# Last mixer step: the product of ones with the beta sum moved behind the states' addition, and the gated y moved ahead of that product's use

### What does this kernel compute?

```python
# x: 2048 tokens x 512; scan over 32 heads of 64, so 16 pairs of heads
zxbca = h @ W_in.T                                   # h: layer norm of x, modulated
states = states * dec + xt[..., None] * bt[:, :, None, :]
yt = einsum('bhpn,bhn->bhp', states, ct) + xt * D
y = y * silu(z_t)                                    # the gated y
mu = y.mean(-1, keepdims=True); var = y.var(-1, keepdims=True)
y = (y - mu) * rsqrt(var + EPS) * gamma + beta       # over all 2048 inner columns
x = x + ga * (y @ W_out.T)                           # ga: the gate row
h = layernorm(x) * (1 + cb) + sb
x = x + gb * ffn(h)                                  # 512 -> 2048 -> 512
```

### Which lines change?

On TensorE the product of `ones` with `wb_sum` stood between the state parts and the mixing of tokens; it now stands behind `add_states` and ahead of the means of `y_sum` and `yy_sum`. On VectorE the gated y stood behind the product of that result with the gate row; it now stands ahead of it. Nothing is added or left out.

```diff
@@ VectorE, last_step
                 mix_scores(s, cur)
                 carry_states(s, cur)
 
+                gated_y(cur[0])
                 dve.wait_ge(gate_step, GATE_STEPS)
                 dve.wait_ge(wsums_psum, 1)
                 nc.vector.tensor_tensor(wb_sum[:], ps[1][:], gate_a[:], ALU.mult).then_inc(s2_ready, 1)
-                gated_y(cur[0])
                 out_low(PAIRS - 1)
                 y_low(cur[0])
@@ TensorE, last_step
                 scores(s, cur)
                 state_parts(s, cur)
-                pe.wait_ge(gate_ready, PAIRS)
-                pe.wait_ge(wsums_step, 2 * PAIRS)
-                nc.tensor.matmul(ps[1][:], lhsT=ones[:], rhs=wb_sum[:], start=True, stop=True).then_inc(wsums_psum, 1)
                 mix_tokens(s, cur)
                 pe.wait_ge(cT_ready, PAIRS)
                 pe.wait_ge(ystats_done, 2 * (PAIRS - 1) - 1)
                 pe.wait_ge(consts_made, 9)
                 nc.tensor.matmul(ps[0][:, 0:OWN], lhsT=minus_mean_w[:], rhs=y_sum[:], start=True, stop=False)
                 add_states(cur)
+                pe.wait_ge(gate_ready, PAIRS)
+                pe.wait_ge(wsums_step, 2 * PAIRS)
+                nc.tensor.matmul(ps[1][:], lhsT=ones[:], rhs=wb_sum[:], start=True, stop=True).then_inc(wsums_psum, 1)
                 pe.wait_ge(ystats_done, 2 * (PAIRS - 1))
                 y_means(y_sum, yy_sum, True)
                 pe.wait_ge(y_ready, PAIRS)
                 y_means(y_raw[i], None, False).then_inc(ystat_psum, 1)
```

### What does the profiler show before the change?

How to read it: one execution, slowest core, us unless ns; L and a number is a source line. 1 busy time by engine, 2 the same in 40 slices (tenths; PEclk the granted TensorE clock), 3 DMA queues, 4 the chain that set the end, 5 groups by cost and what they waited for, 6 DMA issues and landing times.

```text
span 267.7 us, 6195 instructions; the slowest of 8 cores (265.2 to 267.7 us)
## 1 busy us (share of the span) xinstructions
PE 259.0 (97%) x2108; PEld 234.7 (88%) x2108; DVE 204.2 (76%) x426; ACT 150.4 (56%) x328; POOL 174.3 (65%) x160
## 2 busy tenths in 40 slices
PE   6899999999999999999999999999999999999993
PEld 6777989899999989989989998998877799898882
DVE  5674467899789979979977898899887874454645
ACT  4425373946655944844744675494465367675640
POOL 8044398796896796696696589679653555454330
PEclk9999999999999999999999999999999999999999
DMA  6998499439428909707935540942520026666002
GB/s 152 247 330 285 82 203 235 183 87 209 180 61 225 339 8 265 245 2 202 307 121 183 115 179 11 271 153 81 157 82 0 0 82 271 207 192 186 11 4 84
DMA packets 15252, 41.75 MB, mean 156 GB/s; under 512 B 1840, under 2 KB 6128, under 8 KB 12912
## 3 DMA queue, kind: packets, MB, share of 16 engines
q1 hardware_dynamic: 15216, 41.30, 52.0%
HBM read 40.74 MB, written 0.56 MB: 154 GB/s over the span
## 4 chain that ended last, share of the span: by engine, by line
PE 84%; DVE 6%; DMA 3%; issue 3%; ACT 1%; SPq 1%; DVEq 0%; ACTq 0%
PE bank L1373 17%; PE bank L1375 15%; PE bank L1374 15%; DMA w_mod_sb<-w_mod_first_dram 3%; PE bank L1596 3%; PE bank L1574 3%; PE bank L1607 3%; PE bank L1860 2%; PE bank L1645 2%; PE bank L1641 2%; PE bank L1642 2%; PE bank L1857 2%; PE bank L1855 2%; PE bank L1380 2%; PE bank L1586 2%
## 5 line engine op out<-in xcount | busy, mean ns | idle before, releaser
L548 POOL TENSOR_TENSOR w_lo<-w_raw,w_hi 128x512 fp32r<-128x512 f32 x84 | 120.4, 1447 | 44.6 <-ACT w_hi L647 34.0
L1373 PE MATMUL bank<-hT_hi,w_hi 128*128 128x256 f32 x304 | 88.5, 291 | 0.1
L1374 PE MATMUL bank<-hT_lo,w_hi 128*128 128x256 f32 x304 | 85.9, 283 | 0.0
L1375 PE MATMUL bank<-hT_hi,w_lo 128*128 128x256 f32 x304 | 85.9, 283 | 0.0
L647 ACT CAST w_hi<-w_raw 128x512 fp32r<-128x512 f32 x96 | 59.0, 620 | 12.4 <-PE bank L1860 10.8
L1373 PEld LDWEIGHTS bank<-hT_hi,w_hi 128*128 128x128 f32 x304 | 58.1, 191 | 3.4 <-issue 1.4
L1374 PEld LDWEIGHTS bank<-hT_lo,w_hi 128*128 128x128 f32 x304 | 58.1, 191 | 0.6
L1375 PEld LDWEIGHTS bank<-hT_hi,w_lo 128*128 128x128 f32 x304 | 58.1, 191 | 0.0
L1100 DVE SCALAR_TENSOR_TENSOR wb_sum<-o_raw,col,wb_sum 128x512 f32<-128x512 f32 x16 | 25.2, 1576 | 0.0
L969 DVE TENSOR_TENSOR w_lo<-w_raw,w_hi 128x512 fp32r<-128x512 f32 x12 | 8.4, 704 | 16.7 <-ACT w_hi L647 16.7
L574 POOL TENSOR_TENSOR yy_sum<-yy_sum,y_sq 128x256 f32<-128x256 f32 x15 | 13.8, 921 | 10.7 <-ACT y_sq L759 10.7
(11 more groups left out here) (229 smaller groups left out, 556.6 us busy)
## 6 DMA issues: line engine op xcount, KB each, us to landing
w_raw<-w_blocks_dram SPq DMA_DIRECT2D x14, 1024.0 KB, 6.8
w_raw<-w_blocks_dram SPq DMA_DIRECT2D x16, 512.0 KB, 4.1
o_raw<-w_out_dram SPq DMA_DIRECT2D x16, 256.0 KB, 7.1
w_mod_sb<-w_mod_dram SPq DMA_DIRECT2D x4, 1024.0 KB, 11.0
w_mod_sb<-w_mod_first_dram SPq DMA_DIRECT2D x8, 256.0 KB, 8.6
w_raw<-w_blocks_dram SPq DMA_DIRECT2D x8, 256.0 KB, 10.2
e_hT<-cum_rows_scratch SPq DMA_DIRECT2D x16, 128.0 KB, 6.8
cum_b<-cum_rows_scratch SPq DMA_DIRECT2D x14, 128.0 KB, 7.4
```

The source lines that it names most:

```text
L548: nc.gpsimd.tensor_tensor(w_lo[m % 2][:, part], w_raw[m % 2][:, part], w_hi[m % 2][:, part].bitcast(F32), ALU.subtract).then_inc(wlo_pool, 1)
L1373: nc.tensor.matmul(bank, lhsT=hi_l, rhs=hi_r, start=start, stop=False)
L1374: nc.tensor.matmul(bank, lhsT=hi_l, rhs=lo_r, start=False, stop=False)
L1375: return nc.tensor.matmul(bank, lhsT=lo_l, rhs=hi_r, start=False, stop=stop)
```

### How fast was the old version?

| | value |
|---|---|
| median of 3 runs | 268.26 us (267.85 to 268.45) |
| profiled execution | 269.6 us |
| its span, slowest core | 267.7 us (cores 265.2 to 267.7) |
| TensorE busy | 259.0 us (97%), granted clock 1.000 on core 0 |
| VectorE busy | 204.2 us (76%) |
| ScalarE busy | 150.4 us (56%) |
| GpSimd busy | 174.3 us (65%) |

### Did it help?

Change in run time: +0.39%.

Over 20 runs each on one chip the changed kernel took 269.18 us (median, lowest 268.56) and the kernel before 268.43 us (lowest 267.76). The ratio is 1.0039, with an interval of 1.0022 to 1.0057; on 268.26 us that is 1.05 us more (0.6 to 1.5).

The account below looks back on a forecast made before the run. TensorE was taken as the bound: 202.05 + 0.86 (product) + 0.9 (means) + 0.05 to 0.1 (waits) gives 203.9 for the y_raw product, not 203.19; less its restart, 0.45 to 0.55 us slip. Forecast 268.75 us, range 268.2 to 269.2.

Parts of the forecast that it names:

- That TensorE bounds the stage: Last step, state parts to the first product with the last y_raw and behind: TensorE hardly stands idle and forms the chain.
- That the product filled a hole where it stood: Between state parts and mixing: without the 1.05 us beta product mixing starts at about 199.9, not 200.48, but that isn't passed on.
- That the states' addition and gated y come 0.1 us sooner: Behind the mixing: the next product waits for GpSimd's y_sum, so the addition ends near 202.05 instead of 202.16; gated y likewise.
- That behind the addition TensorE has no room for the product: Means already filled the 1.0 us wait for y_raw; with the 0.86 us product there too, everything behind slips 0.45 to 0.55 us.
- 0.05 to 0.1 us for waits: Allowance on TensorE behind the states' addition, on top of 0.86 us for the product and 0.9 for the eight means.
- The work of VectorE moved later still has over half a microsecond to spare: VectorE behind the reordering: its delayed work keeps over 0.5 us of slack, while the out product ends the stage.
- The other side: Wait for gated y: its earlier arrival counts, the beta product overlapped; 0.1 us gained, up to 0.5, gives 267.9 us; faster 0.1.

### Why was the prediction right in direction and short in size?

The forecast was 268.75 us, 0.49 us over the 268.26 of before, from 0.45 to 0.55 us that TensorE was to lose; on that base the ratio gives 1.05 us (0.6 to 1.5), and the stretch from the last state parts to the late rows grew by 0.86 us.

The main cause: the product with the gate row on VectorE, now behind the gated y, releases GpSimd's addition of the gated beta row to x into the moment when VectorE makes the low part of y. That took 1.50 us instead of 0.43, and TensorE, in the last out product, waited for it. The last step grew from 8.84 to 9.70 us (from the state parts to the late rows, means of the eight cores, which lie within 0.03 us), and the kernel by 0.4% (ratio 1.0039, 1.0022 to 1.0057). With GpSimd's addition alone held back until the low parts were done, the low part took 0.42 us and the stretch 9.18 us: without the collision 0.52 of the 0.86 us are gone, and 0.34 us are left, which is TensorE's own slip. VectorE's reordering alone, with TensorE's order as before, brought the same collision (1.50 us) and cost 0.89 us, as much as the whole change without any slip of TensorE.

- **That TensorE bounds the stage: true before but for the wait for gated y, no longer after.** The chain of waits passes through gated y and then the low parts on VectorE (0.55 and 1.43 us of it), and the moved product isn't on it.
- **That the product filled a hole where it stood: right.** Left out, with the collision away, the stretch was 8.74 us: only 0.10 us less than before for a product of 0.86 us.
- **That the states' addition and gated y come 0.1 us sooner, as y_sum is what holds the next product: right in the time.** Gated y ended 4.04 us after the state parts' start instead of 4.16. TensorE stood idle for 0.37 us behind the mixing of tokens, and the product with y_sum began at 199.38, 0.10 us after GpSimd's record of y_sum ended (198.55 + 0.73). That it is y_sum that releases it was read from these times and not tried apart.
- **That behind the addition TensorE has no room for the product, and slips by 0.45 to 0.55 us: right, but 0.1 to 0.2 us too large.** It slipped 0.34 us. The forecast added 0.05 to 0.1 us for waits, which the timeline doesn't show, since TensorE's queue ran full: the moved product began at 200.33, the means of y_sum at 201.19 and those of y_raw at 202.08, 0.86 and 0.89 us apart. Without this term, and without rounding its range up, its own sum gives a slip of 0.36 us.
- **"The work of VectorE moved later still has over half a microsecond to spare": this is the step that failed.** It put what happens on VectorE at nothing: it kept the durations of VectorE's instructions and did not shift GpSimd's addition, which hangs on one of them. The spare time itself was there: with the addition held back, the low part of y was done 0.49 us before the weight load of the product that reads it. With the addition beside it the low part took 1.50 us, 1.07 more, and TensorE waited. In the trace before, GpSimd's addition ran from 201.78 to 203.05 and the low parts from 203.05 on. VectorE's product with the gate row came 2.0 us later in the stretch (its end 4.72 us after the start instead of 2.73), and moved by that the addition falls on them.
- **The other side, that the earlier gated y is what counts: fell.** It came 0.1 us earlier and brought nothing, since it also reads the result of the states' addition. VectorE's reordering alone left it where it was (4.16 us) and cost 0.89 us.
- **The costs don't add.** TensorE's slip of 0.34 us and VectorE's 0.89 us together are 0.86 us, as both end in the same wait, for the low part of y. The forecast slip is real, but in the changed kernel it is hidden in that wait, and the loss came by a way that the prediction had not seen; that the direction was right owes something to luck.

The Trainium skill's page "SBUF — State Buffer", section "Who interferes with whom", has a rule for this: "A DVE instruction with two SBUF inputs contends with a GpSimd instruction that reads SBUF"; one with at most one SBUF input, outside the 2-port modes, does not (DVE is VectorE). By this the low part of y (two SBUF inputs) contends with the addition, and the products that make the gated y, each with one input in PSUM, don't. The traces agree on both: the low part of y was slowed, and beside GpSimd's addition the two products took 0.49 and 0.42 us before, as they did without it after. Its section "Summary: rules for kernel authors" says that the second one to issue "fully blocks" until the first finishes. Here the low part of y ended 0.28 us behind GpSimd's recorded end, less than its own 0.42 us, so the records bear out the block only roughly.

### What carries over to other kernels?

An instruction moved on one engine moves whatever waits for it on another. List those too, with their time windows, and look at what they will run beside: an addition whose result is read only 4 us later (it ended at 203.95, VectorE read its result at 208.03) can still hold up a neighbour engine. If a GpSimd operation has slack, let it wait for a point where VectorE reads PSUM or is idle; a wait on GpSimd alone took back 0.52 of 0.86 us here. And a product that stands ahead of a wait may be filling it: price its place by the hole, not by its length: here 0.86 us of product cost 0.10 us where it stood and 0.44 us behind the states' addition.

### What did the runs show of the hardware that was not expected?

- VectorE's fp32 subtraction of 128x256 took 0.42 to 0.43 us alone and 1.24 or 1.50 us beside GpSimd's 128x512 addition; the addition took 1.27 us alone and 1.62 or 1.72 us when it began inside VectorE's scalar-tensor-tensor of 128x512. That one kept its 0.74 us in every kernel. So of the three in a row the first was not slowed and the other two were.
- GpSimd's addition beside VectorE's product of t_row, which reads a PSUM bank, cost neither anything: 1.28 and 0.75 us with the addition held back.
